# A four-layer graph network on one core: layer 0's source scores by a compare-multiply-sum on VectorE, one-hots by tile

**Profiler page.** One profiled execution on the slowest core, in us unless ns is written; L12 is line 12 of the kernel. 1 busy time (PEld: TensorE's weight loads), 2 busy tenths in 40 slices (PEclk: granted clock), 3 DMA queues, 4 the chain that ended last, 5 costly groups with the idle time before them and its releaser, 6 DMA issues. The chain is left out here.

```text
span 14557.8 us, 175108 instructions
## 1 busy us (share of the span) xinstructions
PE 7682.6 (53%) x50723; PEld 6616.7 (45%) x50724; DVE 7039.8 (48%) x13017; ACT 3661.7 (25%) x8092; POOL 7703.0 (53%) x7083
## 2 busy tenths in 40 slices
PE   1013333335777748888888522222235666666664
PEld 0003333335777746666666422222224555555553
DVE  4972222223555565555555522222236666666665
ACT  0002222223555524444444200000002222222221
POOL 0017777772000026666666377777724666666665
PEclk9996666666777769999999666666656777777777
DMA  0214444443222223333333322222231111111114
GB/s 16 102 38 149 148 147 149 149 149 93 65 66 65 65 62 81 81 81 81 80 81 81 46 50 50 50 50 50 50 25 36 34 35 35 34 35 34 35 35 37
DMA packets 1120110, 1000.81 MB, mean 69 GB/s; under 512 B 256744, under 2 KB 960189, under 8 KB 1119808
## 3 DMA queue, kind: packets, MB, share of 16 engines
q0 software_dynamic: 250368, 580.54, 16.0%
q1 hardware_dynamic: 869436, 417.89, 10.8%
q10 hardware_dynamic: 132, 0.83, 0.0%
HBM read 713.44 MB, written 285.23 MB: 69 GB/s over the span
## 5 line engine op out<-in xcount | busy, mean ns | idle before, releaser
L774 POOL DMA_INDIRECT buf<-node_rows,buf x3504 | 3670.7, 1048 | 2294.9 <-issue 1073.7
L774 POOL DMA_INDIRECT buf<-node_rows_ln,buf x1728 | 1824.9, 1056 | 2938.6 <-ACT buf L1106 1951.5
L788 PE MATMUL psum<-buf 128*128 128x129 f32 x6912 | 1308.7, 375 | 1788.2 <-DMA buf<-node_rows,buf 1788.2
L516 POOL DMA_INDIRECT edge_rows_by_src<-buf x1728 | 1815.0, 1050 | 549.8 <-issue 525.8
L788 PEld LDWEIGHTS psum<-buf 128*128 128x128 f32 x6912 | 1268.9, 288 | 1809.1 <-DMA buf<-node_rows,buf 939.9
L804 PE MATMUL psum<-buf 128*128 128x128 f32 x5200 | 871.8, 309 | 1649.0 <-DVE buf L595 1432.3
L798 DVE TENSOR_TENSOR buf<-buf,psum 128x129 f32 x1728 | 502.8, 291 | 2288.5 <-PE psum L788 2072.4
L804 PEld LDWEIGHTS psum<-buf 128*128 128x128 f32 x5200 | 710.6, 164 | 1679.4 <-issue 1468.7
L1745 DVE TENSOR_REDUCE buf<-psum 128x4 f32<-128x1024 f32 x872 | 1032.1, 1217 | 197.2 <-PE psum L1676 196.2
L1673 PE MATMUL psum<-buf 128*128 128x512 bf16 x1744 | 766.0, 439 | 253.5 <-DVE buf L1745 235.4
L535 ACT COPY buf<-psum 128x512 f32<-128x512 f32 x432 | 253.8, 588 | 2437.1 <-PE psum L804 2436.4
(11 more groups left out here) (279 smaller groups left out, 15733.3 us busy)
## 6 DMA issues: line engine op xcount, KB each, us to landing
buf<-edge_rows_by_src SPq DMA_DIRECT2D x112, 1056.0 KB, 5.6
buf<-edge_rows_by_src SPq DMA_DIRECT2D x110, 1024.0 KB, 6.0
buf<-in_edge_attr SPq DMA_DIRECT2D x864, 128.0 KB, 3.4
buf<-node_rows,buf POOLq DMA_INDIRECT x3504, 2.5
edge_rows_by_src<-buf SPq DMA_DIRECT2D x139, 260.0 KB, 2.6
edge_rows_by_src<-buf POOLq DMA_INDIRECT x1728
buf<-node_rows_ln,buf POOLq DMA_INDIRECT x1728
buf<-records_by_dst SPq DMA_DIRECT2D x864, 4.0 KB
```

Of the source, the lines that this page charges most:

```text
L516: nc.gpsimd.indirect_dma_start(rows, bass.IndirectOffsetOnAxis(ap=at[:, h, t:t + 1], axis=0), st[:, h, t, :], None).then_inc(scattered[h], 16)
L774: nc.gpsimd.indirect_dma_start(rows[:, t, 0:used], None, table, bass.IndirectOffsetOnAxis(ap=stage[:, t:t + 1], axis=0)).then_inc(sem, 16)
L788: last = nc.tensor.matmul(ps[:, q // 3, (q % 3) * W:(q % 3) * W + width], oh[:, 2 * q + s, :], rows[:, 2 * q + s, 0:width], start=(s == 0) ...
```

**Old kernel.**

| what | us |
|---|---|
| median of three runs | 14566.37 |
| the profiled execution | 14559.5 |
| its span, first to last instruction | 14557.8 |
| POOL busy | 7703.0 (53%) |
| PE busy | 7682.6 (53%) |
| DVE busy | 7039.8 (48%) |
| ACT busy | 3661.7 (25%) |

**Computes.**

```python
# layer 0: attention with one softmax over ALL edges, summed by source (row = src, col = dst)
h = x @ W_w + W_b
e = leaky_relu(h[row] @ a_src + h[col] @ a_dst + a_b, 0.01)
out = segment_sum(softmax(e, axis=0) * h[col], row)
# layer 1: messages from edge attributes and both nodes through two matmuls with silu, summed by source
# layer 2: mean of the neighbours' rows by source, two matmuls, relu, norm
# layer 3: attention with four heads and a softmax per destination, summed by destination
```

**Modification.** In layer 0 the source score of each edge is found on DVE: `a_src` is laid out as one row of 6272 values in every partition (`a_rows`, in the place of `tab`, which is free by then), and for each tile one scalar_tensor_tensor compares the numbers 0 to 127 with the edge's place, multiplies with the block's 128 values, and writes the sum of the line to `e1`. The turning, ACT's copies and the expanding matmuls of layer 0 go. The unweighted one-hot isn't kept; the weighted one is made by one tensor_scalar per tile that compares and multiplies with the exponential. The loop runs over units of 32 tiles, so that the maximum, the exponentials, the scaling of `agg` and their turns come 54 times in place of 108; three units of rows are in buffers, in place of four halves. DVE's order in a unit is: the scores of unit n+2, the adds of n, the maximum of n+2, the weighted one-hots of n+1, the negative maximum of n+2. Unused places get their low score where the padding is written, so that the two operations that pushed them down go.

To lay out `a_rows`, the spread phase ends with 49 small diagonals on DVE, 13 matmuls with ones on PE and 13 copies on ACT. It also keeps its lists in `idx` and `loc` themselves. `onehot`, which layers 1 to 3 and now the spread phase use, makes 16 tensor_scalars, one per tile, in place of one tensor_tensor.

```diff
@@ -461,10 +462,12 @@  spread_phase
-        idx2, loc2 = sb([P, NTX], I32), sb([P, NTX])
+        idx2, loc2 = c["idx"], c["loc"]
@@ -536,6 +539,9 @@  ScalarE
+                for g, count in groups:
+                    act.wait_ge(laid, g + 1)
+                    nc.scalar.copy(c["a_rows"][:, 4 * g * P:(4 * g + count) * P], psT[:, g % 2, 0:count * P]).then_inc(a_kept, 1)
...
@@ -562,6 +568,12 @@  TensorE
+                    nc.tensor.matmul(psT[:, g % 2, 0:count * P], c["ones"][:], flat(oh[:, g % 2, 0:count, :]), start=True, stop=True).then_inc(laid, 1)
@@ -592,8 +604,7 @@  VectorE
-                        nc.vector.tensor_tensor(oh[:, h % 2], bc(c["iota"][:].unsqueeze(1), [P, HALF, P]),
-                                                bc(loc2[:, tiles].unsqueeze(2), [P, HALF, P]), ALU.is_equal).then_inc(hot, 1)
+                        onehot(nc, c, oh[:, h % 2], i * (R * HALF) + h * HALF).then_inc(hot, 1)
...
+                    for k in range(count):
+                        last = nc.vector.tensor_scalar(oh[:, g % 2, k, :], c["ident"][:], a_src[:, 4 * g + k, :], None, ALU.mult)
+                    last.then_inc(diagonal, 1)
@@ -764,8 +782,9 @@
 def onehot(nc, c, oh, tile0):
-    return nc.vector.tensor_tensor(oh, bc(c["iota"][:].unsqueeze(1), [P, HALF, P]),
-                                   bc(c["loc"][:, bass.ds(tile0, HALF)].unsqueeze(2), [P, HALF, P]), ALU.is_equal)
+    for t in range(HALF):
+        last = nc.vector.tensor_scalar(oh[:, t, :], c["iota"][:], c["loc"][:, bass.ds(tile0 + t, 1)], None, ALU.is_equal)
+    return last
@@ -814,23 +833,27 @@  l0_edges
-    agg, R = c["agg"], 4
+    agg, a_rows, R, U = c["agg"], c["a_rows"], 3, 2 * HALF
+    NU = NT // U
...
+        rows, oh, found = sb([P, R, U, W]), sb([P, U, P]), sb([P, U, P])
...
             def _(act):
-                        copies(R * i + (h + 1))
...
+                        act.wait_ge(added, i * (4 * R * PAIRS) + (2 * u * PAIRS + 1))
+                        act.wait_ge(weights, n + 1)
+                        nc.scalar.activation(flat(agg[:]), flat(agg[:]), ACT.Copy, scale=fac[:, u % 2:u % 2 + 1]).then_inc(scaled, 1)
...
+                        weigh(n + 2, u % 2)
             def _(pe):
-                        spread(R * i + (h + 1), (h + 1) % 2, blocks)
...
+                def total(n, s):
+                    for half in range(2):
+                        for q in range(PAIRS):
+                            if q % 4 == 0:
+                                pe.wait_ge(weighted, 4 * n + (2 * half + q // 4 + 1))
...
+                        maximum(R * i + (u + 2))
+                        total(R * i + (u + 1), (u + 1) % R)
             def _(dve):
+                def scores(n, k, s, first_pair, rows_at):
+                    for half in range(2):
+                        blocks = blocks_of(ENG.DVE, first_pair + half * PAIRS)
...
+                        for t in range(HALF):
+                            at = half * HALF + t
+                            last = nc.vector.scalar_tensor_tensor(found[:, at, :], c["iota"][:], rows[:, s, at, W - 2:W - 1],
+                                                                  a_rows[:, bass.ds(blocks[t // 2] * P, P)],
+                                                                  ALU.is_equal, ALU.mult, accum_out=e1[:, k, at:at + 1])
...
+                def weigh(n, k, s):
                     dve.wait_ge(weights, n + 1)
-                    nc.vector.tensor_tensor(oh[:, h], hot16[:, h], bc(p[:, h, :].unsqueeze(2), [P, HALF, P]), ALU.mult).then_inc(weighted, 1)
...
+                    for t in range(U):
+                        last = nc.vector.tensor_scalar(oh[:, t, :], c["iota"][:], rows[:, s, t, W - 2:W - 1], p[:, k, t:t + 1],
+                                                       ALU.is_equal, ALU.mult)
+                        if t % 8 == 7:
+                            last.then_inc(weighted, 1)
...
+                def add(n, first_pair, done):
+                    for half in range(2):
+                        blocks = blocks_of(ENG.DVE, first_pair + half * PAIRS)
...
+                        for q in range(PAIRS):
+                            dve.wait_ge(added, done + (half * PAIRS + q + 1))
...
+                with dve.Fori(0, NU // (2 * R)) as i:
+                    for u in range(2 * R):
+                        n = 2 * R * i + u
+                        pair = i * (4 * R * PAIRS) + 2 * u * PAIRS
+                        scores(n + 2, u % 2, (u + 2) % R, pair + 4 * PAIRS, 64 * i + 32 * ((u + 2) // R + 1))
+                        add(n, pair, i * (4 * R * PAIRS) + 2 * u * PAIRS)
+                        raise_max(n + 2)
+                        weigh(n + 1, (u + 1) % 2, (u + 1) % R)
+                        renew(n + 2)
```

More of the change, by code:

```diff
@@ L133, in gnn_kernel @@
             rank_phase(nc, ins, c, blk_a, blk_b, runs, unsorted, rows, listed, ordered, qtab)
-            spread_phase(nc, ins, c, blk_b, runs, unsorted, rows, listed, ordered, qtab, lists)
+            spread_phase(nc, ins, c, blk_b, a_src, runs, unsorted, rows, listed, ordered, qtab, lists)
         agg = sb([P, NB, W])
         c["agg"] = agg
-        l0_edges(nc, c, ins, blk_a, a_src, rows)
+        l0_edges(nc, c, ins, blk_a, rows)
         l0_finish(nc, c)
@@ L444, in _, with spread_phase @@
                 dve.sem_inc(run_known, 1)
-def spread_phase(nc, ins, c, blk_b, runs, unsorted, rows, listed, ordered, qtab, lists):
+def spread_phase(nc, ins, c, blk_b, a_src, runs, unsorted, rows, listed, ordered, qtab, lists):
     es = ExitStack()
@@ L467, in spread_phase @@
         loaded, consts, dve_chain, based, hot, turned, ohT_ready, expanded, evacuated, placed, gathering, kept = (sem() for _ in range(12))
+        diagonal, laid, a_kept = (sem() for _ in range(3))
+        groups = [(g, min(4, NB - 4 * g)) for g in range(-(-NB // 4))]
         rec_got, edge_got, scattered = ([sem() for _ in range(R)] for _ in range(3))
@@ L840, in _ @@
                 for s in range(R):
-                    sp.dma_start(rows[:, s], by_tile[:, s * HALF:(s + 1) * HALF, D:ROW]).then_inc(got[s], 16)
-                with sp.Fori(0, NH // R) as i:
-                    for h in range(R):
-                        sp.wait_ge(summed, R * i + (h + 1))
-                        sp.wait_ge(saved, R * i + (h + 1))
-                        sp.dma_start(rows[:, h], by_tile[:, bass.ds(half_of(i, h, R, R), HALF), D:ROW]).then_inc(got[h], 16)
+                    for half in range(2):
+                        first = s * U + half * HALF
+                        sp.dma_start(rows[:, s, half * HALF:(half + 1) * HALF], by_tile[:, first:first + HALF, D:ROW]).then_inc(got[s], 16)
@@ new lines, in _ @@
+                with sp.Fori(0, NU // R) as i:
+                    for u in range(R):
+                        for half in range(2):
+                            sp.wait_ge(summed, 2 * R * i + (2 * u + half + 1))
+                            sp.wait_ge(saved, 2 * R * i + (2 * u + half + 1))
+                            first = i * (R * U) + (u + R) * U + half * HALF
+                            sp.dma_start(rows[:, u, half * HALF:(half + 1) * HALF], by_tile[:, bass.ds(first, HALF), D:ROW]).then_inc(got[u], 16)
@@ L847, in _ @@
                 for s in range(R):
[L848 removed]
+                    sp.wait_ge(got[s], 32 * (NU // R) + 32)
             @block.scalar
             def _(act):
[L852 to L857 removed]
@@ L897, in maximum @@
                     nc.tensor.matmul(psM[:, 1, 0:1], c["ones"][0:1, :], mrun[:], start=True, stop=True).then_inc(max_spread, 1)
-                def expand(n, sg, blocks):
-                    pe.wait_ge(ohT_ready, 4 * n + (sg + 1))
-                    for t in range(4):
-                        last = nc.tensor.matmul(psE[:, 4 * sg + t:4 * sg + t + 1], ohT[:, sg % 2, t * P:(t + 1) * P],
-                                                flat(a_src[:, bass.ds(blocks[(4 * sg + t) // 2], 1), :]), start=True, stop=True)
-                    last.then_inc(expanded, 1)
@@ L921, in _ @@
+                maximum(0)
+                maximum(1)
+                total(0, 0)
+                with pe.Fori(0, NU // R) as i:
+                    for u in range(R):
+                        maximum(R * i + (u + 2))
+                        total(R * i + (u + 1), (u + 1) % R)
             @block.vector
             def _(dve):
-                def scores(n, s, rows_at):
-                    lp = Chain(dve, dve_chain, start=n * DV + 1)
-                    dve.wait_ge(expanded, 4 * n + 4)
-                    dve.wait_ge(got[s], rows_at)
-                    ad = rows[:, s, :, D + 1:D + 2].rearrange("p t o -> p (t o)")
-                    lp.link(nc.vector.scalar_tensor_tensor(e1[:], psE[:, 0:HALF], ab[:], ad, ALU.add, ALU.add))
-                    lp.link(nc.vector.scalar_tensor_tensor(e2[:], e1[:], 0.01, e1[:], ALU.mult, ALU.max))
-                    lp.link(nc.vector.tensor_scalar(pen[:].unsqueeze(2), loc_of(s), 0.0, -NEG, ALU.min, ALU.mult))
```

(4 more changed lines are left out.)

151 lines of the change are left out of this document (71 added, 80 removed).

**Estimate beforehand.** Layer 0 was taken as a chain of waits between engines, the spread phase and layers 2 and 3 as POOL's; 14559.5 - 474 (layer 0) - 288 (one-hots by tile) = 13797.5, stated as 13800 us, range 13420 to 14290.

**After the run.** Change in run time: -4.2%.

The changed kernel takes 13945.58 us (median of four runs, 13943.70 to 13949.67); the kernel before, run beside it, 14559.81 us (median of four). The ratio is 0.9576, with a 95% interval of 0.956 to 0.9593. The forecast was 13800 us with a range of 13420 to 14290. The profiled execution has a span of 13944.2 us, 613.6 us less than before.

The account below looks back on a forecast made before the run.

Parts of the forecast that it names:

- What bounds the kernel: Layer 0 a chain of waits from engine to engine that no engine fills; POOL's indirect transfers count in the other stages.
- Scores: Layer 0, DVE: each score instruction takes 0.284 us, between 0.21 and 0.46 us; 32 make 9.1 us a unit.
- the third term: Layer 0's score instruction: one more fixed part, 0.073 us, taken for the accumulated sum, giving 0.284 us.
- Rival C: Layer 0's accumulating score instruction runs at half rate: 0.422 us each, unit 28.6 us, 14042 us in all; chance 0.13.
- Weighted one-hot: Layer 0, DVE: 0.144 us per tile, 4.6 us a unit; upper bound about 0.29 us without overlap.
- Block numbers, adds, the small steps: Rest of DVE's unit in layer 0: four groups of register loads 2.2 us, 16 adds 6.7, eight linked steps 1.6.
- The tail of the spread phase: Laying out the a_src rows, some 15 us, is covered by 70 us of POOL's work and costs nothing.
- One-hots by tile, POOL: Shorter POOL stalls: 92 us gained in the spread phase, 96 in layer 2, 100 in layer 3; 0.58 us a half remains.
- B: POOL stages: DVE's series leaves no gap, so POOL is held as long as now; 14092 us; chance 0.18.
- D: Slower: DVE's whole series keeps POOL out in three stages; loss from about 0.21 us per tensor_scalar, 15105 us at 0.29; chance 0.07.
- E: Layer 0 gains nothing: scores pay 0.46 us and 0.1 us for the register address, unit 33 us; 14278 us; chance 0.05.
- Layer 3: Of 139 us less POOL stall, 100 us gained, since 3 us of cover hides most of DVE's longer series.

Follow-up runs that it names:

- the first experiment: The changed kernel with the one-hots of the spread phase and layers 1 to 3 made again by one tensor_tensor per half: 14356.04 us, ratio 0.9854.

**Why the prediction was right or wrong.**

- **What bounds the kernel** was right: layer 0 a chain through PE and ACT, POOL in the spread phase and layer 2. The chain is gone, DVE waits for neither. In layer 3 it was only partly right (below).
- **Scores**: 0.284 us forecast, 0.273 measured. But the reason for the third term was probably not the right one. The sum is a small instruction of 0.08 us that lies beside the next score; 128 columns, the fixed part and one scalar from SBUF make 0.138 + 0.073 + 0.06 = 0.271 us by themselves. No run isolates it. Rival C, 0.422 us, did not happen. The Trainium skill (Vector Engine (DVE) Microarchitecture Reference, Points that are easy to get wrong), by which this form runs at half rate with two such sources, does not agree with these rows.
- **Weighted one-hot**: this is the term that failed. "0.071 + 0.073 = 0.144 us, 32 x 0.144 = 4.6 us" left out the two scalars that each instruction reads from SBUF; it is 0.256 us and 8.2 us, 3.6 us a unit, 54 x 3.6 = 194 us of the 223 that layer 0 fell short. It lies inside the bound that I had kept (0.29 us), so the range held.
- **Block numbers, adds, the small steps**: 2.2, 6.7 and 1.6 us forecast. In the unit above three loads are 0.78 + 0.65 + 0.78 = 2.2 us, the adds without theirs 6.8 and the rest some 1.4 us. That the loads come to the forecast is luck: the fourth, in the middle of the scores, shows no gap, and each of the others is longer than the 0.54 us assumed. Not foreseen was the turn of the loop: the 77.6 us ahead of line 937 are 39 more than 55 x 0.70. Ahead of the first add the changed layer 0 also takes 53.4 us for 43.3, as two units are scored before the loop.
- **The tail of the spread phase at nothing**: right, as the first experiment shows (2.6 us).
- **One-hots by tile, POOL**: the sign and the place were right, the remainder wrong. "4 x 0.144 = 0.58 us a half" was assumed to stay of the stall; 0.1 us does. With the stall of before, 154 and 158 us, the gains are 143.6 and 140.0 us. Rivals B, D and E did not happen. D's price was nearly met, 0.197 us for a tensor_scalar with one scalar where 0.21 was its point, but not its mechanism: POOL is let in during the row of 16.
- The Trainium skill (SBUF — State Buffer, Who interferes with whom) has DVE and POOL share a pair of ports: with DVE in a two-port mode, which a tensor_scalar or a copy can enter, the one that issued first keeps it for the whole instruction. The long tensor_scalar agrees (1.22 us, transfer 2.01), and so does layer 3, where POOL was first and DVE's copy stood for 3.45 us. The same section of the Trainium skill has it that a tensor_tensor was not seen to stall a DMA. This does not agree: beside one of two SBUF inputs, long or in 16 pieces, the transfer took 3.02 and 2.12 us.
- **Layer 3**: 100 us were taken with 3 us of cover for DVE's longer series; 78 came. DVE was nearer to being the bound than I saw: its 593 us of waiting for rows were the reserve, of which 365 went, and the longer one-hot (108 us), the loop's turn (69 us), the split held by POOL's multiplication (63 us) and the wait for the expanded scores (53 us) took up most of those 365. I had read the hold in one direction only, DVE over POOL; the row that would have told, the 1.92 us copy, was in the profile of before.
- **Layer 1 unchanged**: right, 0.4 us.

The two errors, 223 us too little and 52 + 44 - 22 = 74 us too much, leave 149 us, and that is the distance from 13797 to 13946. That they have opposite signs and a third of the larger cancels is luck.

**What to carry to other kernels.**

Price a short instruction by its columns, its fixed part and every scalar that it reads from SBUF: at 128 columns two scalars were nearly half of it. When a wide two-input instruction on DVE stalls POOL's indirect transfers, 16 short ones with one SBUF tensor can free them even where they take longer; but read the hold in the other direction too, what POOL's own instructions do to DVE. And when an engine becomes the bound of a stage, give a part of its work to one that idles there, sized by measured durations: 24 of 32 gave 272 us, all 32 only 74.

**What the runs showed of the hardware.**

- A tensor_scalar of 128 columns on DVE came 0.256 us apart with two scalar operands in SBUF and 0.196 with one, with two on 64 columns 0.223: 0.52 ns a column, 0.06 us for the second scalar and, if the first costs the same, 0.07 us fixed. On POOL the same instruction with two takes 0.83 us.
- POOL's tensor_tensor of 2048 columns held the SBUF operations of DVE that were seen beside it, copies and two-input forms, until its end (3.45 and 3.47 us). POOL's short tensor_scalars hold DVE's two-input scores little: their mean rose from 345 to 371 ns with POOL making all one-hots.
- The first instruction of a loop's turn can come 3 to 6 us late (the longest wait was 9.6 us), on DVE or on ACT, and where it does so changes with code elsewhere: layer 3 of the first experiment is that of before and has 134 us more of this wait on DVE, and 95 us less on ACT (20.3 for 115.4). In the changed kernel's layer 3 it is

```profile
12013.41 3.40 DVE L786 TENSOR_SCALAR buf<-buf 128x128 f32<-128x128 f32 x16 [3.58 <-issue]
```

against 0.60 us within the turn. What decides it was not tried. So a difference of some 47 us can be no part of the edit that is being measured.
